# Node chunks of a graph kernel's second stage four steps behind the edge groups

### What is the reference?

```python
agg = zeros(N, 64); agg = agg.at[src].add(edge_attr); agg = agg.at[dst].add(edge_attr)
h   = relu(concat([x, agg], 1) @ W1 + b1)          # W1: 128 x 128
x   = layernorm(x + h @ W2 + b2)                   # W2: 128 x 64; this is x1
q, k, v = per-head products of x with Wq, Wk, Wv   # 4 heads of 16
alpha = (q[dst] * k[dst]).sum(-1) / 4 * (edge_weight_n2 * edge_weight)[:, None]
msg   = alpha[:, :, None] * v[dst]
x   = layernorm(x + segment_sum(msg, src, N))
```

### What was edited?

Step k of the second stage still takes edge group k, but now node chunk k - 4 (BEHIND) in place of k. Steps 0 to 3 have no node work, and four steps with node work alone follow the last edge group. The numbers of the quads, by which the engines wait for each other, are counted anew (`quads_before`). SyncE issues the load of node chunk k - 2 (AHEAD) in its step k, ahead of the equality matrices of group k, and the store of x1 eight steps behind. The operations themselves and their sizes are the same.

```diff
 LAG = 6
+BEHIND = 4
+AHEAD = 2
...
+        def quads_before(k):
+            if not isinstance(k, int):
+                return 3 * k - 2 * BEHIND
+            return min(k, SB + 1) + 2 * min(max(k - BEHIND, 0), SB + 1)
+
         def quad_of(k, q):
-            return 3 * k + q
...
+        def in_step(k, q):
+            return exists(k) if q == 0 else exists(k - BEHIND)
+
+        def quad(i, off, q):
+            k = at(i, off)[0]
+            if not in_step(k, q):
+                return None
+            u = quad_of(k, q)
+            slot = u % 2 if isinstance(k, int) else (3 * off + q) % 2
+            if q == 0:
+                return u, slot, k, P, tiles(k)
+            return u, slot, k - BEHIND, rows(k - BEHIND), G
...
             def nodes_step(i, off, stores=True):
-                k, s = at(i, off)
+                k = at(i, off - AHEAD)[0]
                 if exists(k):
-                    reuse(sp, S["res"], quad_of(k - 4, 3))
-                    sp.dma_start(nin[off % 4][0:rows(k), :], nodes_of(table, k)).then_inc(node_in[off % 4], 16)
-
+                    if not isinstance(k, int) or k >= 4:
+                        sp.wait_ge(S["res"], quads_before(k + BEHIND - 3))
+                    sp.dma_start(nin[(off - AHEAD) % 4][0:rows(k), :], nodes_of(table, k)).then_inc(
+                        node_in[(off - AHEAD) % 4], 16)
+                k = at(i, off)[0]
+                if exists(k):
                     reuse(sp, chain[2]["sum"], k - 3)
                     w = tiles(k) * (tiles(k) + 1) // 2 * P
                     sp.dma_start(same[0][off % 4][:, 0:w], same_kept[bass.ds(k * P, P), 0:w]).then_inc(
                         same_in[off % 4], 16)
-                k = at(i, off - 4)[0]
+                k = at(i, off - BEHIND - 4)[0]
                 if exists(k) and stores and not (isinstance(k, int) and k < HELD):
                     sp.wait_ge(S["n_x1"], k + 1)
                     sp.dma_start(nodes_of(x1, k), x1n[off % 4][0:rows(k), :]).then_inc(x1_stored[off % 4], 16)
             for n in range(8):
                 nodes_step(0, n)
-            with sp.Fori(2, HELD // 4 + 1) as i:
+            with sp.Fori(2, (HELD + BEHIND) // 4 + 1) as i:
                 for n in range(4):
                     nodes_step(i, n, stores=False)
-            with sp.Fori(HELD // 4 + 1, SB // 4) as i:
+            with sp.Fori((HELD + BEHIND) // 4 + 1, SB // 4) as i:
                 for n in range(4):
                     nodes_step(i, n)
-            for k in range(SB // 4 * 4, SB + 5):
+            for k in range(SB // 4 * 4, SB + BEHIND + 5):
                 nodes_step(0, k)
...
                 if exists(k):
                     pool.wait_ge(S["gidx"], k + 1)
-                    reuse(pool, S["res"], quad_of(k - 4, 1))
+                    if not isinstance(k, int) or k >= 4:
+                        pool.wait_ge(S["res"], quads_before(k - 4) + 1)
...
                 root("e_", i, off - 1)
                 copy_turned(i, off, 2)
                 relu(i, off, 1)
-                square("n_", i, off - 1)
+                square("n_", i, off - 1 - BEHIND)
                 copy_message(i, off - 3)
-                root("n_", i, off - 1)
+                root("n_", i, off - 1 - BEHIND)
                 stage_gidx(i, off + 3)
...
-            for k in range(SB // 4 * 4 - 4, SB + 4):
+            for k in range(SB // 4 * 4 - 4, SB + BEHIND + 2):
...
                 if exists(k):
                     pe.wait_ge(S["e_x1"], k + 1)
-                    pe.wait_ge(S["turn_sb"], quad_of(min(k + 1, SB) if isinstance(k, int) else k + 1, 3))
+                    pe.wait_ge(S["turn_sb"], quads_before(k + 2))
...
-            for k in range(SB // 4 * 4, SB + 4):
+            for k in range(SB // 4 * 4, SB + BEHIND + 2):
...
-                dve.wait_ge(S["res"], quad_of(k, 0) + (1 if pre == "e_" else 3))
+                dve.wait_ge(S["res"], quads_before(k) + 1 if pre == "e_" else quads_before(k + BEHIND + 1))
...
                 add_residual(i, off - 1, 0)
                 deviate("e_", i, off - 1)
                 add_sums("e_", i, off + 1)
-                add_sums("n_", i, off + 1)
+                add_sums("n_", i, off + 1 - BEHIND)
                 sum_squares("e_", i, off - 1)
                 add_residual(i, off - 1, 1)
                 add_residual(i, off - 1, 2)
-                deviate("n_", i, off - 1)
+                deviate("n_", i, off - 1 - BEHIND)
                 normalize("e_", i, off - 1)
                 message(i, off - 2)
-                sum_squares("n_", i, off - 1)
+                sum_squares("n_", i, off - 1 - BEHIND)
                 split_message(i, off - 2)
-                normalize("n_", i, off - 1, kept)
+                normalize("n_", i, off - 1 - BEHIND, kept)
             add_sums("e_", 0, 0)
-            add_sums("n_", 0, 0)
             for n in range(8):
                 both_step(0, n)
-            with dve.Fori(2, HELD // 4) as i:
+            with dve.Fori(2, (HELD + BEHIND) // 4) as i:
                 for n in range(4):
                     both_step(i, n, kept=True)
-            for k in range(HELD, HELD + 4):
+            for k in range(HELD + BEHIND, HELD + BEHIND + 4):
                 both_step(0, k)
-            with dve.Fori(HELD // 4 + 1, SB // 4) as i:
+            with dve.Fori((HELD + BEHIND) // 4 + 1, SB // 4) as i:
                 for n in range(4):
                     both_step(i, n)
-            for k in range(SB // 4 * 4, SB + 3):
+            for k in range(SB // 4 * 4, SB + BEHIND + 2):
                 both_step(0, k)
```

More of the change, by code:

```diff
@@ L55, in build @@
     JF, CH = J * F, SB // 2
-    assert SB % 4 == 1 and HELD % 16 == 0 and SHARED % 4 == 0
+    assert SB % 4 == 1 and BEHIND == 4 and HELD % 16 == 0 and SHARED % 4 == 0
     ROW = 3 * F
@@ L257, in all_sums_landed, with turned_before @@
                 eng.wait_ge(x_stored[s], 16 * ((SB - s) // 2 + 1))
+        def quads_before(k):
+            if not isinstance(k, int):
+                return 3 * k - 2 * BEHIND
+            return min(k, SB + 1) + 2 * min(max(k - BEHIND, 0), SB + 1)
         def quad_of(k, q):
-            return 3 * k + q
+            return quads_before(k) + q - (isinstance(k, int) and k > SB)
+        def in_step(k, q):
[9 more added lines that the diff above has]
+            return u, slot, k - BEHIND, rows(k - BEHIND), G
+        def turned_before(k, q):
+            if q == 1 and in_step(k, 0):
+                return quad_of(k, 1)
+            return quad_of(k - 1, 2) if in_step(k - 1, 1) else quads_before(k)
         @block.sync
@@ L590, in copy_turned @@
             def copy_turned(i, off, q):
-                k = at(i, off)[0]
-                if not exists(k):
+                if quad(i, off, q) is None:
                     return
-                u, v = quad_of(k, q), (3 * off + q) % 2
-                w = tiles(k) * P if q == 0 else G * rows(k)
+                u, v, k, n, count = quad(i, off, q)
                 act.wait_ge(S["turned"], u + 1)
                 reuse(act, S["hid"], u - 1)
-                nc.scalar.copy(xaT[v][:, 0:w], t_ps[q // 2][:, 0:w]).then_inc(S["turn_sb"], 1)
+                nc.scalar.copy(xaT[v][:, 0:count * n], t_ps[q // 2][:, 0:count * n]).then_inc(S["turn_sb"], 1)
             def relu(i, off, q):
-                k = at(i, off)[0]
-                if not exists(k):
+                if quad(i, off, q) is None:
                     return
-                u, v = quad_of(k, q), (3 * off + q) % 2
-                w = tiles(k) * P if q == 0 else G * rows(k)
+                u, v, k, n, count = quad(i, off, q)
                 act.wait_ge(S["hid"], u + 1)
                 reuse(act, S["y"], u - 2)
-                nc.scalar.activation(hT[q][:, 0:w], h_ps[v][:, 0:w], ACT.Relu,
+                nc.scalar.activation(hT[q][:, 0:count * n], h_ps[v][:, 0:count * n], ACT.Relu,
                                      bias=b1x[:, 0:1]).then_inc(S["hid_sb"], 1)
@@ L775, in turn @@
             def turn(i, off, q):
-                k = at(i, off)[0]
-                if not exists(k):
+                if quad(i, off, q) is None:
                     return
+                step = at(i, off)[0]
+                u, v, k, n, count = quad(i, off, q)
                 if q == 0:
                     pe.wait_ge(S["e_added"], k + 1)
-                    reuse(pe, S["turn_sb"], quad_of(k - 1, 2))
-                    n, rows_in, count = P, xg[off % 4], tiles(k)
+                    rows_in = xg[off % 4]
                 else:
                     pe.wait_ge(S["n_added"], k + 1)
[L785 to L789, removed]
+                    rows_in = nin[off % 4][:, (q - 1) * G * ROW:q * G * ROW]
+                if q < 2:
+                    reuse(pe, S["turn_sb"], turned_before(step, q))
+                else:
+                    reuse(pe, S["turn_sb"], quads_before(step))
+                    reuse(pe, S["x_turn_sb"], min(step - 1, SB + 1) if isinstance(step, int) else step - 1)
```

(23 more changed lines are left out.)

### Where does the old version spend its time?

How to read it: one execution, slowest core, us unless ns; L and a number is a source line. 1 busy time by engine, 2 the same in 40 slices (tenths; PEclk the granted TensorE clock), 3 DMA queues, 4 the chain that set the end, 5 groups by cost and what they waited for, 6 DMA issues and landing times. The chain is left out here.

```text
span 3271.2 us, 48803 instructions
## 1 busy us (share of the span) xinstructions
PE 1579.7 (48%) x14858; PEld 1251.4 (38%) x14858; DVE 1830.6 (56%) x5119; ACT 749.9 (23%) x1866; POOL 2533.9 (77%) x1673
## 2 busy tenths in 40 slices
PE   1122243333333333333218888878887888883000
PEld 0122232333333333333216666566665666652000
DVE  1233354444444444444417766777676776675998
ACT  0000000000000000000014444444444444442222
POOL 0255688888888888888876888888888888886998
PEclk9555555555555555555559888888888888886555
DMA  9988865555555556556444555555555555563687
GB/s 208 197 164 162 194 120 107 94 102 106 104 92 108 102 92 119 92 98 112 71 98 120 122 123 122 125 146 141 142 141 145 151 141 143 141 152 84 227 301 258
DMA packets 607214, 446.95 MB, mean 137 GB/s; under 512 B 494722, under 2 KB 514402, under 8 KB 607178
## 3 DMA queue, kind: packets, MB, share of 16 engines
q1 hardware_dynamic: 411304, 343.85, 35.4%
q0 software_dynamic: 187664, 76.94, 23.5%
q10 hardware_dynamic: 8210, 25.75, 1.9%
HBM read 229.34 MB, written 217.04 MB: 136 GB/s over the span
## 5 line engine op out<-in xcount | busy, mean ns | idle before, releaser
L438 POOL DMA_INDIRECT table<-pays,targets x391 | 629.0, 1609 | 301.3 <-DMA table<-zeros 127.4
L438 POOL DMA_INDIRECT acc<-pays,targets x391 | 649.8, 1662 | 135.5 <-issue 123.5
L438 POOL DMA_INDIRECT table<-payd,targetd x391 | 607.5, 1554 | 146.3 <-issue 117.7
L475 POOL DMA_INDIRECT edge_rows<-table,gidx x391 | 397.2, 1016 | 134.6 <-issue 113.1
L748 PE MATMUL pair<-parts,sames 128*128 128x64 bf16 x5856 | 272.0, 216 | 354.0 <-issue 237.7
L748 PEld LDWEIGHTS pair<-parts,sames 128*128 128x128 bf16 x5856 | 247.2, 113 | 401.9 <-issue 390.3
L748 PE MATMUL pair<-parts,samed 128*128 128x64 bf16 x2928 | 172.9, 241 | 433.1 <-DVE samed L930 433.1
L803 PE MATMUL pair<-xaT,w 128*128 128x512 f32 x588 | 364.1, 705 | 0.0
L814 PE MATMUL pair<-w,hT 128*128 128x64 f32 x2350 | 338.8, 294 | 0.0
L814 PEld LDWEIGHTS pair<-w,hT 128*128 128x128 f32 x2350 | 333.0, 218 | 1.6
L748 PEld LDWEIGHTS pair<-parts,samed 128*128 128x128 bf16 x2928 | 157.5, 130 | 448.3 <-DVE samed L930 448.3
(11 more groups left out here) (108 smaller groups left out, 3120.2 us busy)
## 6 DMA issues: line engine op xcount, KB each, us to landing
node_rows<-table SPq DMA_DIRECT2D x97, 768.0 KB
same_kept<-sames SPq DMA_DIRECT2D x97, 320.0 KB, 3.9
sames<-same_kept SPq DMA_DIRECT2D x97, 320.0 KB, 3.2
table<-zeros SPq DMA_DIRECT2D x2, 12672.0 KB, 61.7
table<-zeros SPq DMA_DIRECT2D x24, 1056.0 KB
acc<-zeros SPq DMA_DIRECT2D x22, 1152.0 KB, 6.3
node_out<-in_x SPq DMA_DIRECT2D x97, 256.0 KB, 3.0
table<-node_out SPq DMA_DIRECT2D x97, 256.0 KB, 3.7
```

The costliest lines, as they stand in the source:

```text
L438: nc.gpsimd.indirect_dma_start(dest[:, :], bass.IndirectOffsetOnAxis(ap=target[c][off % 4][:, g:g + 1], axis=0), pay[c][off % 4][:, g * F: ...
L475: nc.gpsimd.indirect_dma_start(xg[off % 4][0:n, g * ROW:(g + 1) * ROW], None, table[:, :], bass.IndirectOffsetOnAxis(ap=gidx[off % 4][0:n, ...
```

### How long did it take before?

| | |
|---|---|
| median of 3 runs | 3277.89 us (3276.12 to 3281.12) |
| the profiled execution's own time | 3272.91 us |
| its span in the profile | 3271.2 us |
| busy in the span: GpSimd (POOL) | 2533.9 us, 77% |
| VectorE (DVE) | 1830.6 us, 56% |
| TensorE (PE) | 1579.7 us, 48% |
| ScalarE (ACT) | 749.9 us, 23% |
| granted TensorE clock, mean | 0.669 |

### Did it help?

The kernel needs nearly the same time, 0.27% less.

| | before | after |
|---|---|---|
| median (lowest to highest, 7 runs each) | 3278.31 us (3274.93 to 3281.12) | 3268.47 us (3265.94 to 3273.98) |
| ratio, 95% interval | | 0.9973, 0.9961 to 0.9985 |
| the profiled execution's own time | 3272.91 us | 3273.98 us |
| GpSimd, VectorE, TensorE, ScalarE busy | 2533.9, 1830.6, 1579.7, 749.9 us | 2539.2, 1830.5, 1591.9, 749.0 us |

The change takes 9.8 us off the median, 4.9 to 12.8 us by the interval. The two profiled executions don't show it: that of before was faster than all seven timed runs of before, that of after was the slowest of its seven.

A forecast was written before the change was run, and what follows sets the result against it. The prediction took GpSimd to set the second stage's steady pace, unchanged, with only the ends moving: -15 us at the start and +6 us at the end, summing to -9 us, so 3269 us, in a range of 3257 to 3280 us.

The forecast's parts named there:

- GpSimd sets the pace of the middle, and the change leaves it alone: Second stage's steady part: GpSimd waits only about 6 us between 1800 and 2800 us; the 13.2 us step should stay.
- The start gives about 15 us: Second stage's ramp: without node chunks in steps 0 to 3, about 15 of 19 us of GpSimd's index-tile waits go.
- steps of 6 to 8 us: Steps 0 to 3 without node chunks: estimated at 6 to 8 us each, against 5 us for four gathers.
- the 19 us: Ramp before the change: GpSimd's four index-tile waits, 4.18 + 4.03 + 6.02 + 6.37 us, some 19 us above issue time.
- The end loses 6 us: Stage's end: four later node chunks cost 28 us against about 25 us of slack; third stage starts about 6 us later.
- The moved loads count as 0: Moved loads may shift DMA traffic against GpSimd's operations; counted as 0 with some spread.
- The slower gathers that the prediction feared: Steady scatters or gathers a tenth of a microsecond slower each, node tail adding 15 us: about 3290 us; slower had chance 0.08.
- the sum of 9 us: Whole kernel: -15 us at the start and +6 us at the end make -9 us, 3269 us.

### Why the prediction came true, and where its steps were off

The forecast was 3269 us, a start of the second stage shorter by 15 us and an end longer by 6 us. The measured change is -9.8 us (3278.31 to 3268.47 us, ratio 0.9973, 0.9961 to 0.9985). Its main cause is the shorter start of the second stage: GpSimd, which sets the stage's pace, reaches its first scatter 40.25 and 36.32 us behind its first gather in two traces, in place of 50.32 and 50.28 us. The middle did not become shorter beyond its spread, and the end became longer. When GpSimd's first scatter alone was held back in the changed kernel, to 47.00 us, the time was that of before again (3278.39 us beside 3278.58 us, ratio 1.000, 0.9991 to 1.0009). The end of the stage, where the node chunks now come four steps late, gives 5 to 7 us of it back.

- **GpSimd sets the pace of the middle, and the change leaves it alone: right as far as the traces tell.** Between 1800 and 2800 us, in the first trace of either kernel, GpSimd is busy or in the 0.30 us between two operations; no gap is longer than 0.31 us. The prediction read some 6 us of its idle time as waits for other engines or a DMA, but these are such gaps too. From first scatter to last gather it took 1210.1 and 1214.6 us before, 1217.6 and 1211.3 us after. These differ as much within a kernel as between the two; the 6.3 us between the two traces of after lie in the gathers, busy for 380.4 and 373.5 us. A difference of a few us could hide in that spread and stays open. So does whether the 3.7 us between -6.1 us (start and end in the traces) and -9.8 us (timed) are more than spread.
- **The start gives about 15 us: right in its mechanism, at the upper end in its size.** GpSimd's waits for the index tile fell as foreseen, but the start became shorter by 10.1 us in one trace and 14.0 us in the other. A third trace, of the changed kernel with some transfers left out at the stage's end alone, has a start of 35.13 us, 15.2 us shorter. The prediction estimated steps of 6 to 8 us, and no row gave them. Beside the 5 us that four gathers take, such steps leave 1 to 3 us of each of the four waits, 4 to 12 us of the 19 us that these waits took before. That is a gain of 7 to 15 us, of which the prediction put down the upper end. It also took the steps before as 11.2 to 11.3 us, though the first of the three in its rows is 8.8 us (1707.86 to 1716.63 us). After the change the steps took 6.2, 7.0 and 11.0 us in the first trace and 5.7, 6.9 and 7.4 us in the second. In the first trace TensorE was granted 0.50 of its clock, 1.2 GHz, nearly all the time from 1710 to 1725 us; in the second it was back at 1.00, 2.4 GHz, from 1720 us. Before, with three quads in a step in place of one, it was granted 1.00 from 1710 to 1725 us. Eight matmuls of the projection took 1.80 us at the lower level and 1.00 us at the higher one. The Trainium skill says in "TensorE: Matmul & The Clock Gate", Part 1, that the throttled state is the default and activity releases it. The traces agree in that the clock fell behind 3.08 and 3.82 us in which TensorE stood idle after the change, where its longest wait in these steps was 1.6 us before; why it then stayed at 0.50 for some 15 us in the first trace, with TensorE busy almost throughout, stays open. That the clock made the difference in step 3 is likely but was not shown: extra matmuls meant to hold it up ran out before the first rows came, the clock stood at 0.50 again in step 0, and the start stayed at 41.77 us.
- **The end loses 6 us: right in its size, incomplete in its cause.** The prediction let the last node chunks hold back the third stage, 28 us later than before, while the scatters ended as before. The last x1 did come 57.6 and 59.2 us behind the last gather, in place of 31.0 and 30.4 us. The scatters did not end as before, though: the last one ended 59.0 and 59.9 us behind the last gather in place of 54.1 and 53.8 us. In the first trace its landing, at 3006.15 us, is what released the third stage, and SyncE's wait for the last stores of x1 was over at 3005.3 us; in the second the two came within 0.2 us of each other. A group of scatters waits until the group before has landed, and this took up to 5.85 us where loads of node rows and stores of x1 were under way, against 2.3 to 2.5 us before the change, where SyncE issued no load of node rows behind the last gather. With the last loads of node rows and the last stores of x1 left out, four of five waits were 2.3 to 2.6 us (the fifth, of 7.06 us, was for messages that ScalarE copies), but the last x1 then held the third stage back by itself, 63.3 us behind the last gather. So the late scatters and the late node chunks end within 1 us of each other, and either one alone would bring most of the loss. The Trainium skill says in "DMA: Bandwidth & Descriptors", Queues, rings and completion order, that a DMA engine takes turns between the queues that have work for it; the longer landings beside SyncE's transfers agree with that.
- **The moved loads count as 0: right within the spread.** With the loads of node rows two steps later than in the change the time was 3268.03 us, ratio 0.9966 (0.9954 to 0.9978). The slower gathers that the prediction feared, 1038 ns in the mean in the first trace after, were 1019 ns in the second, beside 1019 and 1025 ns before. The four other traces of kernels with the change have 1015, 1028, 1037 and 1039 ns. So slow gathers come and go, and whether the change makes them likelier is not shown.

That the sum of 9 us came so close to the 9.8 us timed is in part luck, as a part of the stage differs by up to 6.3 us between two traces of one kernel. The start gave 3 us less than put down (12.0 us in the mean of two traces), and the timed medians lie 3.7 us beyond what start and end show there. The first trace is of the slowest of the seven timed runs and has the longest start, 40.25 us beside 36.32 and 35.13 us, so part of the 3.7 us may be that its start is not the usual one; this is not shown.

### What carries over to other kernels?

Where one engine sets the pace of a stage and never waits in its middle, look at its waits at the stage's ends: work that this engine doesn't need can be moved out of the first steps, and what it costs in the last steps is seen from the slack to whatever ends the stage. Check the last waits twice, once for the moved work itself and once for the transfers it brings into a part that had fewer. When an effect is smaller than a run's spread, compare the parts of a stage over several traces, and take the one part back by itself to see whether the gain goes.

### What did the hardware show that was not expected?

- With less work TensorE was slower: in the steps without node chunks it stood idle for 3.08 and 3.82 us, the granted clock then fell back to 0.50 (1.2 GHz) where it had been 1.00 (2.4 GHz) before the change, and how long it stayed there differed from run to run. The start of the changed kernel was 36.32 us in one run and 40.25 us in another.
- GpSimd's wait for a group of scatters to land was 2.3 to 2.5 us at the end of both traces of before, where SyncE issued a load of 192 KB and stores of x1 but no load of node rows. It was up to 5.85 us in the first and 4.99 us in the second trace of after, beside loads of up to 768 KB and stores of 256 KB.
- The same kernel's middle part differed by 4.5 us between two runs of before and by 6.3 us between two runs of after; in the latter the mean gather between 1800 and 2800 us was 1038 and 1019 ns.
